# Two split node pairs per slot and four places for node rows in a graph-attention kernel

### What is the reference?

```python
q, k, v = x @ Wq + bq, x @ Wk + bk, x @ Wv + bv
e = edge_attr @ We
alpha = einsum('ehc,ehc->eh', q[dst], k[src] + e) / sqrt(C)
alpha = segment_softmax(alpha, dst)                    # over the edges of one destination
out = segment_sum((v[src] + e) * alpha[:, :, None], dst)
result = layernorm(x + out + x @ Ws + bs)              # eps 1e-5, no scale, no shift
```

### What was edited?

The pairs at places 1 and 3 of a slot are in parts. The high and low parts of node rows have two buffers each instead of one, so that ScalarE's cast waits for the products of the split pair two before, not one before. The cast and the subtraction for the pair at place 1 of the next slot are added at the end of the present slot: on ScalarE behind the copy of k, on VectorE between the pairs of places 1 and 2. The node rows y have four places instead of five. The scaling of node rows stays on VectorE. Tensors of the last step that lie over y and xT are laid out anew.

```diff
--- before.py
+++ after.py
@@ -35,7 +35,7 @@
 TINY = 1e-16
 SCALE = float(C) ** -0.5
 
-RX, RY = 3, 5
+RX, RY = 3, 4
 RIN = 4
 RK = 2
 RD = 10
@@ -47,7 +47,7 @@
 FLAG_STEPS = 7
 FRONT = 14
 PER_SLOT = 4
-IN_PARTS = (3,)
+IN_PARTS = (1, 3)
 SIGNALS = 12
 SCATTER_FROM = 48
 LATE = 11
@@ -116,7 +116,7 @@
 
 
         xT = sb("xT", [P, RX, KC, NG, P])
-        x_part = [sb(f"x_part{i}", [P, KC, 2, P], F32R) for i in range(2)]
+        x_part = [[sb(f"x_part{i}{h}", [P, KC, 2, P], F32R) for h in range(2)] for i in range(2)]
         y = sb("y", [P, RY, NG, D])
         square = [sb(f"square{i}", [P, D]) for i in range(2)]
         ssq = [sb(f"ssq{p}", [P, NG]) for p in range(2)]
@@ -185,10 +185,12 @@
         x_flat = xT[:].rearrange("p r c j n -> p (r c j n)")
         y_flat = y[:].rearrange("p r j d -> p (r j d)")
         esame = [x_flat[0:EW, i * TILES:(i + 1) * TILES] for i in range(EB)]
-        epk, etot, egoes = (x_flat[0:H, (EB + i) * ENTRIES:(EB + i + 1) * ENTRIES] for i in range(3))
-        zrec, emv, ez = (y_flat[0:EW, i * EB * D:(i + 1) * EB * D].rearrange("p (b d) -> p b d", b=EB) for i in range(3))
-        erun, epeak, eupto, ekeep = (y_flat[0:H, 3 * EB * D + i * ENTRIES:3 * EB * D + (i + 1) * ENTRIES]
-                                     for i in range(4))
+        zrec, emv = (y_flat[0:EW, i * EB * D:(i + 1) * EB * D].rearrange("p (b d) -> p b d", b=EB) for i in range(2))
+        ez = y_flat[0:EW, 2 * EB * D:(2 * EB + OB) * D].rearrange("p (b d) -> p b d", b=OB)
+        eupto, ekeep = (y_flat[0:H, (2 * EB + OB) * D + i * ENTRIES:(2 * EB + OB) * D + (i + 1) * ENTRIES]
+                        for i in range(2))
+        epk, etot, egoes = (x_flat[0:H, EB * TILES + i * ENTRIES:EB * TILES + (i + 1) * ENTRIES] for i in range(3))
+        erun, epeak = (x_flat[0:H, EB * TILES + (3 + i) * ENTRIES:EB * TILES + (4 + i) * ENTRIES] for i in range(2))
         eshare = sb("eshare", [EW, EB * H])
         egoto = sb("egoto", [EW, OB], I32)
         enext = sb("enext", [EW, OB])
@@ -670,9 +672,9 @@
                 if n is not None:
                     u, b = divmod(p, 2)
                     act.wait_ge(x_in[u % RX], (u // RX + 1) * 16)
-                    if n:
-                        act.wait_ge(node_mm, pair_in_parts(n - 1) + 1)
-                    nc.scalar.copy(x_part[0][:], xT[:, u % RX, :, 2 * b:2 * b + 2, :]).then_inc(x_high, 1)
+                    if n >= 2:
+                        act.wait_ge(node_mm, pair_in_parts(n - 2) + 1)
+                    nc.scalar.copy(x_part[0][n % 2][:], xT[:, u % RX, :, 2 * b:2 * b + 2, :]).then_inc(x_high, 1)
 
             def high(t):
                 if not is_tile(t):
@@ -767,6 +769,7 @@
                         normalise(t)
                     square_z(DRAIN - 1)
                 copy_k(s)
+                high_x(pair_at(s + 1, 1))
                 if pair_at(s, 2) is not None:
                     node_pair(pair_at(s, 2))
 
@@ -926,8 +929,8 @@
                 if n is not None:
                     u, b = divmod(p, 2)
                     dve.wait_ge(x_high, n + 1)
-                    nc.vector.tensor_tensor(x_part[1][:], xT[:, u % RX, :, 2 * b:2 * b + 2, :],
-                                            x_part[0][:].bitcast(F32), ALU.subtract).then_inc(x_low, 1)
+                    nc.vector.tensor_tensor(x_part[1][n % 2][:], xT[:, u % RX, :, 2 * b:2 * b + 2, :],
+                                            x_part[0][n % 2][:].bitcast(F32), ALU.subtract).then_inc(x_low, 1)
 
             def low(t):
                 if not is_tile(t):
@@ -1173,6 +1176,8 @@
                 for k in (1, 2):
                     if pair_at(s, k) is not None:
                         node_pair(pair_at(s, k))
+                    if k == 1:
+                        low_x(pair_at(s + 1, 1))
 
             def entry_messages(b):
                 if b == 0:
@@ -1258,10 +1263,11 @@
                 over(pe, biased, p - 3 if p < FRONT else p - 1)
                 if parts_of(p) is not None:
                     pe.wait_ge(x_low, parts_of(p) + 1)
+                    rows = [x_part[a][parts_of(p) % 2] for a in range(2)]
                     terms = [(c, a, w) for c in range(KC) for a, w in ((0, 0), (0, 1), (1, 0))]
                     for i in range(2):
                         for n, (c, a, w) in enumerate(terms):
-                            ins = nc.tensor.matmul(node_bank(p)[:, i * D:(i + 1) * D], x_part[a][:, c, i, :],
+                            ins = nc.tensor.matmul(node_bank(p)[:, i * D:(i + 1) * D], rows[a][:, c, i, :],
                                                    w_s[w][:, c, :], start=(n == 0), stop=(n == len(terms) - 1))
                     ins.then_inc(node_mm, 1)
                     return
```

### What did one profiled run look like?

How to read it: one execution, slowest core, us unless ns; L and a number is a source line. 1 busy time by engine, 2 the same in 40 slices (tenths; PEclk the granted TensorE clock), 3 DMA queues, 4 the chain that set the end, 5 groups by cost and what they waited for, 6 DMA issues and landing times. The chain is left out here.

```text
span 1224.8 us, 27363 instructions
## 1 busy us (share of the span) xinstructions
PE 1190.3 (97%) x7807; PEld 1090.8 (89%) x7807; DVE 1085.5 (89%) x3365; ACT 725.7 (59%) x2298; POOL 825.7 (67%) x746
## 2 busy tenths in 40 slices
PE   8899999999999999999999999999999999999993
PEld 6788999999999999989999999999999989999992
DVE  6699988888888888899999999999999999999994
ACT  4455555655666655566666666666666556666662
POOL 1566666666656566557777777777777767777765
PEclk9999999999999999999999999999999999999996
DMA  7998988788888888743443544444443534544421
GB/s 240 311 306 300 333 286 287 267 291 293 276 287 276 287 286 287 245 159 114 118 127 108 152 128 132 124 140 148 133 143 123 157 118 131 163 130 130 137 72 45
DMA packets 107120, 238.48 MB, mean 195 GB/s; under 512 B 25183, under 2 KB 39566, under 8 KB 106972
## 3 DMA queue, kind: packets, MB, share of 16 engines
q1 hardware_dynamic: 78652, 167.40, 40.7%
q0 software_dynamic: 28320, 69.34, 18.8%
HBM read 155.96 MB, written 88.58 MB: 200 GB/s over the span
## 5 line engine op out<-in xcount | busy, mean ns | idle before, releaser
L561 POOL DMA_INDIRECT rows_in<-xrows_dram,slot x308 | 341.3, 1108 | 85.5 <-issue 82.8
L1290 PE MATMUL bank<-w_kv,sd 128*128 128x512 f32 x1176 | 311.9, 400 | 0.0
L1270 PE MATMUL bank<-w_y,xT 128*128 128x256 f32 x1224 | 288.8, 382 | 10.9 <-DMA xT<-xt_dram 6.1
L589 POOL DMA_INDIRECT out_dram<-area,where x196 | 222.4, 1134 | 66.2 <-issue 53.7
L1270 PEld LDWEIGHTS bank<-w_y,xT 128*128 128x128 f32 x1224 | 224.7, 191 | 38.8 <-issue 6.3
L665 ACT ACTIVATE square<-y 128x256 f32<-128x256 f32 x392 | 160.0, 409 | 155.3 <-DVE var L903 89.9
L1290 PEld LDWEIGHTS bank<-w_kv,sd 128*128 128x128 f32 x1176 | 210.7, 188 | 37.4
L684 ACT CAST sd<-bank 128x512 fp32r<-128x512 f32 x196 | 115.1, 587 | 165.4 <-PE bank L1282 165.4
L1290 PE MATMUL bank<-w_s,sd 128*128 128x256 f32 x1176 | 190.5, 297 | 0.4 <-DVE area L1061 0.4
L1290 PE MATMUL bank<-w_q,sd 128*128 128x264 f32 x1176 | 183.0, 291 | 0.0
L1290 PEld LDWEIGHTS bank<-w_e,e_part 128*128 128x128 f32 x1176 | 165.9, 188 | 15.6
(11 more groups left out here) (132 smaller groups left out, 1875.9 us busy)
## 6 DMA issues: line engine op xcount, KB each, us to landing
xT<-xt_dram SPq DMA_DIRECT2D x98, 512.0 KB, 5.1
out_dram<-y SPq DMA_DIRECT2D x98, 512.0 KB, 4.1
eT<-et_dram SPq DMA_DIRECT2D x98, 256.0 KB
dst_all<-dst_row_dram SPq DMA_DIRECT2D x49, 256.0 KB, 4.1
ahead<-rows_in SPq DMA_DIRECT2D x42, 256.0 KB, 5.3
rows_in<-ahead SPq DMA_DIRECT2D x84, 128.0 KB, 2.5
rows_in<-xrows_dram,slot POOLq DMA_INDIRECT x392
out_dram<-area,where POOLq DMA_INDIRECT x196, 3.1
```

Of the source, the lines that this page charges most:

```text
L561: nc.gpsimd.indirect_dma_start(out=rows_in[:, t % RIN, i, :], out_offset=None, in_=xrows, in_offset=bass.IndirectOffsetOnAxis(ap=slot[:, t ...
L589: nc.gpsimd.indirect_dma_start(out=out, out_offset=bass.IndirectOffsetOnAxis(ap=where[:, t:t + 1], axis=0), in_=zout[:, t % RZ, :], in_off ...
L1270: ins = nc.tensor.matmul(node_bank(p)[:, i * D:(i + 1) * D], xT[:, u % RX, c, 2 * b + i, :], w_y[:, c, :], start=(c == 0), stop=(c == KC - 1))
L1290: ins = nc.tensor.matmul(to, rows[a][:, c * P:(c + 1) * P], weights[b][:, c, :], start=(first and n == 0), stop=(last and n == len(terms) ...
```

### How fast was the old version?

| what | value |
|---|---|
| time, median of 3 runs | 1225.94 us (1224.35 to 1226.11) |
| profiled execution | 1226.58 us, span 1224.8 us |
| busy, share of span | TensorE 97%, VectorE 89%, ScalarE 59%, GpSimd 67% |
| 200 to 500 us (node pairs in slots), 300 us | TensorE 300.0, VectorE 260.3, ScalarE 180.8, GpSimd 188.0 busy; DMA share 0.84 |
| 530 to 1130 us (no node pairs), 600 us | TensorE 596.5, VectorE 558.6, ScalarE 375.5, GpSimd 444.5 busy; DMA share 0.44 |
| L929, VectorE subtracts the high part of node rows, 200 to 500 us | 28 times, 676 ns each, 18.9 us busy |
| store of node rows, issue to landing | 4.1 us (median), 512 KB |

### Did it help?

Change in run time: +3.8%.

The changed kernel took 1273.64 us (median of 8 runs, 1271.77 to 1274.91) against 1226.98 us (also of 8) for the kernel before beside it: a ratio of 1.0378, 95% interval 1.0364 to 1.0391. Its profiled execution has a span of 1271.0 us.

The account below looks back on a forecast made before the run. VectorE, not TensorE, was to set the slot: 10.65 + 0.6 + 0.7 = 11.95 us, 1.1 us more in 44 slots, about 47 us, plus perhaps 3 us for four places. Forecast 1274 us, range 1248 to 1292.

Parts of the forecast that it names:

- TensorE gains at most 0.3 us a slot: On TensorE, the second split pair, at place 1, saves at most 0.3 us of a slot of about 10.9 us.
- VectorE's loop was already 10.65 us long: VectorE's slot loop without waits for TensorE: some 10.65 us, including 1.2 us waiting for ScalarE's high part of messages.
- The subtraction adds 0.6 us: In VectorE's loop, the added subtraction, shaped like L929, takes 0.6 us from start to start.
- The wait for the cast adds 0.6 to 0.7 us: VectorE's subtraction waits 0.6 to 0.7 us for ScalarE's 0.5 us cast behind two squares and the copy of k.
- 1.1 us more in each of 44 slots, about 47 us, and 1274 us in all: VectorE's loop grows to 11.95 us and sets the slot: 1.1 us more in 44 slots, about 47 us; 1274 us.
- Four places cost perhaps 3 us, in the dense work at the start: Biases reusing node-row places wait little for stores, which land in 4.1 us: perhaps 3 us in the dense starting work.
- The other side: the message wait absorbs the new work, 1213 us: VectorE's message wait absorbs the new work, TensorE stays the bound, 0.3 us times 44 come off: 1213 us; faster 0.07.

### Why was the prediction right, and where its sizes were off?

The prediction was 1274 us, slower; measured were 1273.64 us, 46.7 us more than before. The main cause is that VectorE's loop of a slot, which is serial work and round trips to ScalarE, became longer than TensorE's, from 10.9 to 12.0 us: by a wait for ScalarE's new cast, which stands late in ScalarE's list, and by the subtraction itself. With the cast alone moved ahead of ScalarE's squares of the place-1 pair, the kernel took 1239.75 us in place of 1273.64 us, so the late cast costs 33.9 us, the largest term.

Three runs that lead from the kernel before to the changed one give the whole sum. "A slot" is the mean from the 9th to the 44th edge tile:

| step | time, us | difference | a slot, us |
|---|---|---|---|
| before | 1226.98 | | 10.88 |
| four places for node rows | 1231.07 | +4.1 | 10.93 |
| and split products at place 1, from borrowed rows | 1220.70 | -10.4 | 10.61 |
| and the cast and the subtraction, cast early | 1239.75 | +19.1 | 11.18 |
| and the cast late (the change) | 1273.64 | +33.9 | 12.01 |

- **TensorE gains at most 0.3 us a slot.** This held. A plain pair took 1.54 us to the next block's start, a split one 1.41 us, and what follows a plain pair began some 0.2 us late; the split products alone brought 0.32 us a slot. In the change this gain is lost, as TensorE waits 1.02 us a slot for VectorE's bias, and with plain products put back the kernel took 1273.28 us.
- **VectorE's loop was already 10.65 us long, because the wait for the messages is a round trip and no free room.** This held for work that stands outside that wait, as the change's does. With the split products alone VectorE hardly waited for TensorE (1.1 us in 300), still waited 1.16 us a slot for the messages, and the slot took 10.61 us; the subtraction at the end of the slot then made it 0.58 us longer. With ScalarE's cast of the messages put ahead of two other works in the changed kernel, the wait fell by 0.78 us and 22.7 us came off.
- **The subtraction adds 0.6 us.** This held from the 9th tile on: 0.58 us a slot. In the eight slots before, it cost 0.4 us in all. From 200 to 500 us of the changed kernel it lasted 668 to 693 ns, and what followed it at once started 0.60 us after it. The Trainium skill, page "VectorE: DVE Perf Modes", section "The TRN2 errata — SBUF-src ops pay a fixed extra latency per instruction", gives 691 ns for a float32 tensor_tensor add of 512 elements; the trace agrees where VectorE was idle before it (0.69 us), while behind another instruction it costs only the 0.60 us.
- **The wait for the cast adds 0.6 to 0.7 us.** Right in its mechanism, too small in its size: VectorE's idle time was 0.72 us a slot, and the whole slot lost 0.83 us (12.01 - 11.18) by the late cast. The mis-sized piece is the cast: the sum took 0.5 us for it, but it lasted 0.62 us, and VectorE could begin only 0.65 us after its start (321.24 to 321.89). The 0.1 us beyond the idle time is overlap that is lost: where the subtraction directly follows the scaling it starts 0.08 us before the scaling's recorded end; with the late cast it starts 0.74 us after it. From the start of the scaling to that of the subtraction it is 1.89 us with the late cast (320.00 to 321.89) and 1.05 us with the early one (316.38 to 317.43), 0.84 us less. The Trainium skill, page "Perfetto Trace Analysis", section "Tensor Engine Instruction (MATMUL, LD_WEIGHTS)", says that VectorE and ScalarE execute strictly first in, first out; the trace agrees, as the cast, whose rows were there, ran only behind two squares and the copy of k.
- **1.1 us more in each of 44 slots, about 47 us, and 1274 us in all.** The count is right: 87 subtractions of node rows ran in place of 43. The slot was forecast at 11.95 us and took 12.01. But the slots are not alike. From the 9th tile on a slot grew by 1.12 us. In the eight slots before, which run without message work, the added cast and subtraction cost 3.4 us together (88.3 against 84.9 us with the split products alone), 0.4 us each in place of 1.4 us later; these slots grew by 1.0 us all the same, 8.0 us together, of which 2.9 us are those of the four places. So the wait was taken too small and the first slots too dear, and the agreement within 0.4 us is in part luck. Nor do the terms give 1274 us exactly: 47 and 3 us on the 1225.94 us known then make 1276 us.
- **Four places cost perhaps 3 us, in the dense work at the start.** The four places alone cost 4.1 us. VectorE waited for stores between 32 and 50 us, 6.8 us in all. Its first edge subtraction came no later; the first eight slots took 83.2 us in place of 80.3, with the longest of these waits (2.68 us) among them, and from the 16th tile on both kernels have the same pace.
- **The other side: the message wait absorbs the new work, 1213 us.** It did not, because the change doesn't put the subtraction there. Moved into that wait together with the cast, it does fit: in each of eight slots whose rows came in time the slot took 10.30 us, as long as without the added work. The kernel as a whole took 1238.36 us, as in other slots the cast waited for the load of its rows (ScalarE waited 55.5 us in 22 times over 300 us) and held up the squares and the messages' cast behind it. That all slots would gain if the rows came in time was not tried.

### What carries over to other kernels?

An engine that is 84% busy can be the bound, as VectorE is in the changed kernel: add to its busy time the waits that another engine can only end after this one's own previous result, and compare that sum, not the busy share, with the slot. Such a wait is no room for work that stands elsewhere in the engine's list, but it can hold work that stands right in it. When work is added that one engine prepares for another, look at what stands ahead of it in the first engine's list; here the place of a 0.6 us cast in a list was worth 34 us, and the arithmetic that it served only 10 us. Prefer a place where the preparing engine is idle and its input is already loaded.

### What did the runs show that was not expected?

- A load that lands just in time holds nobody up until its user is moved ahead. In the changed kernel ScalarE never waited for the load of node rows between 200 and 500 us; with the cast moved to the middle of the slot it waited 55.5 us in 22 times, though the median load still landed 5.3 us after its issue (4.8 us before the change).
- The releaser that the profile names can be one instruction too late. ScalarE's squares are put down to VectorE's variance (87.8 us), but the code makes them wait for the bias just ahead of it (and for an older variance, long done):

```profile
315.99 0.67 DVE L898 TENSOR_TENSOR y<-bank,bias_s 128x512 f32<-128x512 f32 x1
316.59 0.15 DVE L906 TENSOR_SCALAR var<-ssq 128x4 f32<-128x4 f32 x1
```

```profile
316.74 0.42 ACT L667 ACTIVATE square<-y 128x256 f32<-128x256 f32 x1 [3.26 <-DVE var L906]
```

In these lines of the changed kernel (VectorE, then ScalarE) the bias ends at 316.66, the variance at 316.74, and the square begins at 316.74. The times alone would allow either, but after the bias of place 1, which no variance follows, the square also begins 0.09 us behind its end (319.40 and 0.68 us, then 320.17). Read as a wait for the variance, the round trip through the bias would have been missed.
